# Expert stage of a four-stage attention and feed-forward kernel: rows carry their token numbers, results are scattered tile by tile into the output

## The edit

The rows become 257 words wide: word 256 holds the token's number (4096 in the padding rows). The front stores `x_sb` with the shared expert added, group by group, as `token_base` in DRAM. In the expert loop a tile has four row slots in place of two. GpSimd reads the token numbers from the row slot, gathers the 128 rows of `token_base` into `kept` (numbers above 4095 are skipped), VectorE writes `y` as the sum of the down product and `kept`, where ScalarE copied the product before, and GpSimd scatters `y` straight into the output. The gather-back, the last additions and the eight output stores after the loop are gone. A row slot is loaded again when the scatter of the tile that was in it four tiles before has landed.

```diff
@@ -1466,9 +1466,11 @@
...
-    rows_in = nc.dram_tensor("expert_rows_in", (NE * P, D), F32, kind="Internal").ap()
-    rows_out = nc.dram_tensor("expert_rows_out", (NE * P, D), F32, kind="Internal").ap()
-    out_view = io["out"].rearrange("b s d -> (b s) d").rearrange("(t p) d -> p t d", p=P)
+    RW = D + 1
+    rows_in = nc.dram_tensor("expert_rows_in", (NE * P, RW), F32, kind="Internal").ap()
+    base = nc.dram_tensor("token_base", (T * P, D), F32, kind="Internal").ap()
+    base_view = base.rearrange("(t p) d -> p t d", p=P)
+    out_rows = io["out"].rearrange("b s d -> (b s) d")
...
@@ -1476,13 +1478,14 @@
...
-        routed = sb("d_routed", [P, T, D])
+        routed = sb("d_routed", [P, T, RW])
+        base_out = sem("d_base_out")
...
@@ -1499,7 +1502,8 @@
...
-            zeros = m1.sb("d_zeros", [P, D])
+            zeros = m1.sb("d_zeros", [P, RW])
+            token_no = m1.sb("d_token_no", [P, T], U32)
...
@@ -1538,18 +1542,22 @@
...
+                sp.dma_start(token_no[:, :], io["token_no"].rearrange("(t p) -> p t", p=P), allow_slow_non_contiguous=True).then_inc(s["id_in"], 16)
...
-                sp.wait_ge(s["zeroed"], 1)
+                sp.wait_ge(s["zeroed"], 2)
...
                 for i in range(2):
...
-                    sp.dma_start(dst.rearrange("(n p) d -> p n d", p=P), zeros[:, :].unsqueeze(1).broadcast_to([P, n, D])).then_inc(s["z_in"], 16)
+                    sp.dma_start(dst.rearrange("(n p) d -> p n d", p=P), zeros[:, :].unsqueeze(1).broadcast_to([P, n, RW])).then_inc(s["z_in"], 16)
+                for g in range(G):
+                    sp.wait_ge(s["res_done"], 2 * (g + 1))
+                    sp.dma_start(base_view[:, g * GT:(g + 1) * GT, :], x_sb[:, g * GT:(g + 1) * GT, :]).then_inc(base_out, 16)
...
@@ -1666,7 +1674,10 @@
...
-                dve.memset(zeros[:, :], 0.0).then_inc(s["zeroed"], 1)
+                dve.memset(zeros[:, D:RW].bitcast(U32), T * P).then_inc(s["zeroed"], 1)
+                dve.memset(zeros[:, 0:D], 0.0).then_inc(s["zeroed"], 1)
+                dve.wait_ge(s["id_in"], 16)
+                dve.tensor_copy(routed[:, :, D].bitcast(U32), token_no[:, :]).then_inc(s["id_set"], 1)
...
@@ -1725,7 +1736,7 @@
...
-                            dve.tensor_scalar(routed[:, t, :], x_sb[:, t, :], mv[:, t, 0:1], score[:, bass.ds(t, 1)], ALU.subtract, ALU.mult).then_inc(s["scored"], 1)
+                            dve.tensor_scalar(routed[:, t, 0:D], x_sb[:, t, :], mv[:, t, 0:1], score[:, bass.ds(t, 1)], ALU.subtract, ALU.mult).then_inc(s["scored"], 1)
...
@@ -1816,28 +1827,31 @@
...
                 pool.wait_ge(s["route"], DEST)
                 pool.wait_ge(s["z_in"], 32)
+                pool.wait_ge(s["id_set"], 1)
                 for t in range(T):
                     pool.wait_ge(s["scored"], t + 1)
                     pool.indirect_dma_start(rows_in, bass.IndirectOffsetOnAxis(ap=dest[:, t:t + 1], axis=0), routed[:, t, :], None).then_inc(s["scattered"], 16)
                 pool.wait_ge(s["scattered"], 16 * T)
-        row_in = sb("d_row_in", [P, 2, D])
+        SLOTS = 4
+        row_in = sb("d_row_in", [P, SLOTS, RW])
...
+        kept = sb("d_kept", [P, 2, D])
         y = sb("d_y", [P, 2, D])
...
-        r_in = [sem(f"de_r_in{i}") for i in range(2)]
+        r_in = [sem(f"de_r_in{i}") for i in range(SLOTS)]
+        kept_in = [sem(f"de_kept_in{i}") for i in range(2)]
         y_out = [sem(f"de_y_out{i}") for i in range(2)]
-        y_in = [sem(f"de_y_in{g}") for g in range(G)]
...
-        LOADS = [(NE + 1 - i) // 2 for i in range(2)]
+        LAST = [(NE + 1 - i) // 2 for i in range(2)]
         def real(j):
@@ -1845,38 +1859,41 @@
         def steps(eng, body):
-            first, last = 4, (NE - 3) // 2 * 2
+            first, last = 4, (NE - 3) // 4 * 4
             for j in range(-1, first):
-                body(j, j % 2)
-            with eng.Fori(first // 2, last // 2) as u:
-                body(2 * u, 0)
-                body(2 * u + 1, 1)
+                body(j, j % SLOTS)
+            with eng.Fori(first // 4, last // 4) as u:
+                for i in range(4):
+                    body(4 * u + i, i)
             for j in range(last, NE + 1):
-                body(j, j % 2)
+                body(j, j % SLOTS)
+        def loaded(eng, j, slot):
+            have(eng, r_in[slot], 4 * (j - slot) + 16)
         @block.sync
...
             def load_rows(j, slot):
-                have(sp, s["rT_done"], j - 1)
+                have(sp, s["rT_done"], j - SLOTS + 1)
+                have(sp, y_out[slot % 2], 8 * (j - SLOTS - slot % 2) + 16)
                 sp.dma_start(row_in[:, slot, :], rows_in[bass.ds(j * P, P), :]).then_inc(r_in[slot], 16)
+            load_rows(0, 0)
+            load_rows(1, 1)
             def step(j, slot):
-                if real(j + 1):
-                    load_rows(j + 1, 1 - slot)
+                if real(j + 3):
+                    load_rows(j + 3, (slot + 3) % SLOTS)
             steps(sp, step)
-            for g in range(G):
-                sp.wait_ge(s["res_done"], GT * (g + 1))
-                sp.dma_start(out_view[:, g * GT:(g + 1) * GT, :], x_sb[:, g * GT:(g + 1) * GT, :]).then_inc(s["out_done"], 16)
-            sp.wait_ge(s["out_done"], 16 * G)
...
             def transpose_rows(j, slot):
-                have(pe, r_in[slot], 8 * (j - slot) + 16)
+                loaded(pe, j, slot)
                 have(pe, s["rT_used"], j)
...
@@ -1886,7 +1903,7 @@
                 have(pe, s["rT_used"], j + 1)
                 have(pe, s["h_done"], j - 1)
...
-                    mm = pe.matmul(b_gu[slot][:, :], rT[:, k, :], w_gu[:, bass.ds(e, 1), k, :, :], start=(k == 0), stop=(k == KD - 1))
+                    mm = pe.matmul(b_gu[slot % 2][:, :], rT[:, k, :], w_gu[:, bass.ds(e, 1), k, :, :], start=(k == 0), stop=(k == KD - 1))
...
@@ -1900,7 +1917,7 @@
                 have(pe, s["hT_used"], j + 1)
                 have(pe, s["y_used"], j - 1)
...
-                    mm = pe.matmul(b_y[slot][:, 0:D], hT[:, f, :], w_dn[:, bass.ds(e, 1), f, :], start=(f == 0), stop=(f == KF - 1))
+                    mm = pe.matmul(b_y[slot % 2][:, 0:D], hT[:, f, :], w_dn[:, bass.ds(e, 1), f, :], start=(f == 0), stop=(f == KF - 1))
...
             transpose_rows(0, 0)
@@ -1908,23 +1925,19 @@
             def step(j, slot):
...
                 if real(j - 1):
-                    down(j - 1, 1 - slot, experts % E1)
+                    down(j - 1, (slot + 3) % SLOTS, experts % E1)
                 if real(j + 1):
-                    gate_up(j + 1, 1 - slot, experts // E1)
+                    gate_up(j + 1, (slot + 1) % SLOTS, experts // E1)
                 if real(j):
                     transpose_hidden(j)
                 if real(j + 2):
-                    transpose_rows(j + 2, slot)
+                    transpose_rows(j + 2, (slot + 2) % SLOTS)
             steps(pe, step)
...
             def step(j, slot):
-                if real(j - 1):
-                    have(act, s["y_done"], j)
-                    have(act, y_out[1 - slot], 8 * (j - 1 - (1 - slot)))
-                    act.copy(y[:, 1 - slot, :], b_y[1 - slot][:, 0:D]).then_inc(s["y_used"], 1)
                 if real(j):
...
                     have(act, s["y_done"], j)
@@ -1932,7 +1945,7 @@
                 if real(j + 1):
                     have(act, s["gu_done"], j + 2)
                     have(act, s["h_done"], j + 1)
-                    act.activation(sg[:, :], b_gu[1 - slot][:, 0:F1], ACT.Silu).then_inc(s["silu_done"], 1)
+                    act.activation(sg[:, :], b_gu[(slot + 1) % 2][:, 0:F1], ACT.Silu).then_inc(s["silu_done"], 1)
...
@@ -1943,35 +1956,55 @@
                 have(dve, s["gu_done"], j)
                 dve.tensor_copy(rT[:, :, :].rearrange("p k n -> p (k n)"), b_r[:, 0:KD * P]).then_inc(s["rT_used"], 1)
+            def add_kept(j, slot):
+                have(dve, s["y_done"], j + 1)
+                have(dve, kept_in[slot % 2], 8 * (j - slot % 2) + 16)
+                have(dve, y_out[slot % 2], 8 * (j - slot % 2))
+                dve.tensor_tensor(y[:, slot % 2, :], b_y[slot % 2][:, 0:D], kept[:, slot % 2, :], ALU.add).then_inc(s["y_used"], 1)
+            dve.memset(kept[:, :, :], 0.0).then_inc(s["kept_set"], 1)
             copy_rows(0)
             def step(j, slot):
                 if real(j + 2):
                     copy_rows(j + 2)
+                if real(j - 1):
+                    add_kept(j - 1, (slot + 3) % SLOTS)
                 if real(j + 1):
                     have(dve, s["silu_done"], j + 2)
                     have(dve, s["hT_done"], j + 1)
-                    dve.tensor_tensor(hid[:, :], b_gu[1 - slot][:, F1:2 * F1], sg[:, :], ALU.mult).then_inc(s["h_done"], 1)
+                    dve.tensor_tensor(hid[:, :], b_gu[(slot + 1) % 2][:, F1:2 * F1], sg[:, :], ALU.mult).then_inc(s["h_done"], 1)
             steps(dve, step)
-            for t in range(T):
-                if t % GT == 0:
```

(39 more changed lines are left out.)

## The program it belongs to

```python
xn = layernorm(x)
logits = xn @ router_w                          # 8 experts
expert_idx = argmax(logits)
score = sigmoid(max(logits))
xs = xn * score[:, None]
for e in range(8):
    m = (expert_idx == e)[:, None]
    xe = where(m, xs, 0.0)
    h = silu(xe @ gate_w[e]) * (xe @ up_w[e])   # 256 -> 256
    out = out + where(m, h @ down_w[e], 0.0)
shared = silu(xn @ shared_gate_w) * (xn @ shared_up_w) @ shared_down_w
x = x + out + shared
```

## Baseline

| what | value |
|---|---|
| time, median of 3 runs | 1997.13 us (1996.82 to 2000.54) |
| span of the profiled execution | 1996.9 us |
| TensorE matmul busy, share of the span | 1730.3 us (87%) |
| VectorE / ScalarE / GpSimd busy | 1347.3 / 1178.8 / 913.8 us |
| first row load of the expert loop issued | 1791.57 us |
| last store of the expert loop issued | 1946.06 us |
| 1850 to 1900 us: TensorE busy, granted clock | 43.51 of 50 us, 1.00 |
| 1941 to 1997 us: TensorE busy, granted clock | 3.06 of 56 us, 0.55 |
| 1941 to 1997 us: GpSimd busy, VectorE busy | 32.31 us, 11.95 us |

### One profiled run, no edit

One profiled execution on the slowest core, in us unless ns is written; L12 is line 12 of the kernel. 1 busy time (PEld: TensorE's weight loads), 2 busy tenths in 40 slices (PEclk: granted clock), 3 DMA queues, 4 the chain that ended last, 5 costly groups with the idle time before them and its releaser, 6 DMA issues. The chain is left out here.

```text
span 1996.9 us, 49472 instructions
## 1 busy us (share of the span) xinstructions
PE 1730.3 (87%) x17248; PEld 1428.5 (72%) x17249; DVE 1347.3 (67%) x3073; ACT 1178.8 (59%) x2181; POOL 913.8 (46%) x870
## 2 busy tenths in 40 slices
PE   4788888878999995899999999999999996888880
PEld 3666666655888885788888888888888883674540
DVE  5999999956344445688787888778787873752222
ACT  3777777743232223688888888888888873322220
POOL 2677767723000001566666666666666650251116
PEclk8899999978999998899999999999999998999995
DMA  5000000013000002200000000000000003022215
GB/s 155 7 6 5 5 7 5 3 48 126 1 0 0 0 0 74 70 10 4 8 8 8 8 8 8 8 8 5 7 8 8 9 5 120 21 71 64 71 61 171
DMA packets 62571, 60.31 MB, mean 30 GB/s; under 512 B 11088, under 2 KB 58320, under 8 KB 61872
## 3 DMA queue, kind: packets, MB, share of 16 engines
q1 hardware_dynamic: 57568, 46.03, 7.5%
q0 software_dynamic: 4944, 13.51, 2.0%
HBM read 40.90 MB, written 18.61 MB: 30 GB/s over the span
## 5 line engine op out<-in xcount | busy, mean ns | idle before, releaser
L1417 POOL TENSOR_TENSOR c_qk_p<-c_qk,c_zero 128x512 f16<-128x512 f32 x128 | 133.1, 1040 | 269.9 <-PE c_b_t L1203 146.3
L1298 ACT COPY c_qkT<-c_b_t 128x1024 f16<-128x1024 f16 x256 | 255.6, 999 | 0.0
L1347 DVE TENSOR_REDUCE c_ssq<-c_sq 128x4 f32<-128x512 f32 x256 | 173.5, 684 | 86.0 <-ACT c_sq L1281 82.4
L1241 PEld LDWEIGHTS c_b_out<-c_wm,c_pc 128*128 128x128 f32 x1536 | 198.0, 188 | 19.5 <-DVE c_pc L1376 5.8
L1241 PE MATMUL c_b_out<-c_wm,c_pc 128*128 128x256 f32 x1536 | 203.7, 282 | 5.1 <-DVE c_pc L1376 3.3
L1190 PE MATMUL c_b_q<-c_wq,c_xT 128*128 128x512 f32 x768 | 202.3, 400 | 0.0
L1354 DVE SCALAR_TENSOR_TENSOR c_qk<-c_b_k,c_inv,c_gain 128x128 f32<-128x128 f32 x512 | 144.1, 344 | 83.1 <-ACT c_inv L1288 83.1
L1190 PEld LDWEIGHTS c_b_q<-c_wq,c_xT 128*128 128x128 f32 x768 | 147.3, 192 | 34.8
L1232 PE MATMUL c_b_pc<-c_probT,c_ctx_z 128*128 128x128 f32 x1024 | 147.7, 288 | 9.1 <-issue 5.1
L841 ACT ACTIVATE b_sg<-b_gate 128x512 f32<-128x512 f32 x64 | 38.3, 598 | 192.0 <-PE b_gate L779 191.8
L1419 POOL TENSOR_TENSOR c_qk_p<-c_qk,c_qk_p 128x512 f16<-128x512 f32 x128 | 151.1, 1181 | 0.0
(11 more groups left out here) (288 smaller groups left out, 4509.8 us busy)
## 6 DMA issues: line engine op xcount, KB each, us to landing
d_row_in<-expert_rows_in SPq DMA_DIRECT2D x39, 128.0 KB, 2.0
expert_rows_out<-d_y POOLq DMA_DIRECT2D x39, 128.0 KB, 2.0
x_sb<-in_x SPq DMA_DIRECT2D x4, 1024.0 KB, 8.8
c_ctx_z<-in_ctx SPq DMA_DIRECT2D x64, 64.0 KB, 2.3
out<-x_sb SPq DMA_DIRECT2D x8, 512.0 KB, 3.2
expert_rows_in<-d_zeros SPq DMA_DIRECT2D x1, 2560.0 KB, 17.1
expert_rows_in<-d_zeros SPq DMA_DIRECT2D x1, 2432.0 KB, 10.7
a_ctx<-in_ctx SPq DMA_DIRECT2D x32, 64.0 KB, 1.8
```

The source lines that it names most:

```text
L1241: mm = pe.matmul(b_out[:, 0:D], pc[a][:, h, :], wm[b][:, ch.c * CH + h, :], start=(ch.c == 0 and h == 0 and m == 0), stop=(ch.c == CHUNKS ...
L1298: act.copy(qkT[:, i, :, :, :].rearrange("p a h n -> p (a h n)"), b_t[i][:, :].bitcast(F16)).then_inc(s["t_used"], 1)
L1347: dve.tensor_reduce(ssq[:, i * CH:(i + 1) * CH], sq[:, i, :].rearrange("p (h d) -> p h d", d=HD1), AX.X, ALU.add).then_inc(s["ssq_done"], 1)
L1417: pool.tensor_tensor(high[:, 0], qk[:, 0, :], zero[:, :].broadcast_to([P, CH * HD1]), ALU.add).then_inc(s["q_high"], 1)
```

## Forecast, written ahead of the run

A closed chain through the row slot, about 7.8 us a tile, was to bound the expert loop in place of TensorE's 3.78 us: 1997 - 49 + 140 + 4 = 2092 us, range 2060 to 2145 us.

## Timing with the edit

The edit cost 5.9% of the run time.

| | before | after |
|---|---|---|
| median time | 1998.49 us (1996.82 to 2000.54, 4 runs) | 2117.97 us (2112.63 to 2121.13, 4 runs) |
| span of the profiled execution | 1996.9 us | 2119.3 us |

The change made the kernel slower: the ratio of after to before is 1.0591, with a 95% interval of 1.0578 to 1.0603.

The account below looks back on a forecast made before the run.

Parts of the forecast that it names:

- The links of the trip: Expert loop: addition leads through scatter, load, transposes and copy to the next addition, one whole trip for each tile.
- The size of the trip: Expert loop: one trip per tile takes about 7.8 us in place of 3.78.
- GpSimd's time to begin: GpSimd in the expert loop: 0.30 us to begin, counted in each trip.
- The gather's start and the gap behind it: GpSimd in the expert loop: the gather ahead of the scatter takes 0.97 us and a gap of 0.30.
- The scatter's landing: Expert loop: the scatter to its landing takes 2.4 us of each trip.
- the trip 9.2 us: Expert loop: indirect DMAs slower for their bounds check or queued behind each other, giving about 2142 us.
- The load: Expert loop: the row load into the freed slot takes 2.12 us of each trip.
- From the load's landing to VectorE's copy: Expert loop: 0.84 us from the row load's landing to the start of VectorE's copy.
- How many trips: Expert loop: the longer trip holds for the 35 tiles from the fifth on, adding 140 us.
- What was removed: After the loop: gathering, adding and storing, 49 us, go but for the tail of the last scatter.
- The front: Ahead of the expert loop: longer rows, base stores and token numbers cost 4 us.
- The other side: Expert loop: the trip is no bound, the loop keeps 3.78 us, about 1952 us; chance of faster 0.06.

## Afterwards

### Why the prediction was right

It forecast 2092 us, slower, and 2117.97 us were measured, inside its range of 2060 to 2145 us. The mechanism was the one forecast. The terms of its sum that were off all missed to the same side, and none made good for another: in the profiled runs 15 us in the loop, 7.6 us after it and 4.9 us ahead of it make up the 27 us between 2092 and the span of 2119.3 us.

**The main cause.** A row slot could be loaded again only when the scatter of the tile four before had landed, and VectorE's copy of the rows from that load stood ahead of the next addition, which the next scatter needs. This closed one trip of addition, gather start, scatter, load, transposes and copy for every tile: 8.14 us in place of 3.78, 35 times, 153 us. The chip shows it directly: with eight row slots in place of four and every DMA kept, the kernel took 1959.24 us, 158.7 us less, at about 3.7 us a tile.

**The links of the trip.** The prediction said that the order of the copy and the addition on VectorE made it one trip a tile. With the addition put ahead of the copy alone, the kernel took 2004.94 us, and a tile took 5.09 us, one trip of about 10 us for two tiles. It also counted the start of a gather in every trip; with the scatter put ahead of the gather alone, it took 2053.38 us, 64.6 us less, and the trip fell from 8.14 to 6.31 us.

**The size of the trip.** The prediction put it at 7.8 us and it was 8.12 us in the trip read piece by piece, 8.14 us on average. GpSimd's time to begin was put at 0.30 us, from its gap between two gathers that wait for nothing, and took 0.74 us from the end of the addition. The gather's start and the gap behind it, put at 0.97 and 0.30 us, took 1.03 and 0.30 us. The scatter's landing, put at 2.4 us, took 2.44. So the indirect DMAs, with their bounds check, were not slower by anything like what would have made the trip 9.2 us. The load, put at 2.12, took 2.06, with 0.17 us for SyncE ahead of it, which had no term. From the load's landing to VectorE's copy, put at 0.84 us, it was 0.61 us. The addition starts 0.34 us after the copy does, so that the copy counts 0.34 and not 0.42 us. The mis-sized term is mainly GpSimd's begin, 0.44 us a trip or 15 us in all; the other differences together took 3 us back. For the scatter a rule of the Trainium skill gives nearly the same: "DMA: Bandwidth & Descriptors", section "Anatomy of one DMA — SWDGE (gpsimd) path", fits about 2.0 us plus the bytes over 436 GB/s to a DMA from GpSimd, which would be an estimate of 2.3 us for 128 KB; the trace has 2.44. The same section says that a semaphore fires only when the last byte is confirmed. Here the load of the slot is issued 0.17 us after the scatter's landing and 1.58 us after the end of the 1.03 us that GpSimd spends on it, which agrees.

**How many trips.** It said 35, for the loads of all tiles from the fifth on, and there were 35: the scatters of the first tile and of the 36th start 285.0 us apart, and the last three scatters follow within 6.8 us. Before, the stores of the same two tiles were 132.0 us apart (1804.71 to 1936.67). The difference is 153 us where the prediction had 140. The stretch from the first row load to the last result DMA grew by 155 us; the 2 us left over lie at the two ends of the loop, outside the trips.

**What was removed.** The prediction gave back 49 us for the gathers, additions and stores after the loop. 41.4 us came back: 50.8 us after the last store of the loop became 9.4 us. It assumed that the kernel ends when the last scatter has landed, but the landing is 2.1 us after the start, and the span ends 9.4 us after it. This term was 7.6 us too large, and what fills the 7 us behind the landing stays open.

**The front.** Put at 4 us, it was 8.9 us in the profiled run. Of these, 3.3 us are TensorE's longer wait behind the load of the token numbers. 5.3 us were already there when SyncE issued the first load of the stage; in the other three variants, whose earlier stages are the same, that figure is 1.1 to 1.9 us, so most of it is a difference between runs. The profiled run, at 2121.13 us, was also the slowest of the four.

**The other side.** The prediction's way to a faster kernel was a trip that does not bind, with about 1952 us. It did bind, but with the trip cut by eight slots the kernel took 1959.24 us, 2.1% less than before (1.9 to 2.2%). So removing the work after the loop is worth having; with four slots the trip cost more than three times what the removal gave.

### What to carry to other kernels

When a buffer is freed by a DMA at the end of the pipeline and filled by one at its head, write down the whole way round, through the program order of every engine on it, and count how many tiles one way round covers: its length over that number is a floor for the period, however idle every engine is. The number of slots alone doesn't tell this: four slots gave one tile per trip here, because the rows were used two tiles ahead, the scatter came one behind and the copy stood ahead of the addition; with the addition first, the same four slots gave two. The order of two instructions on an engine with time to spare, the copy and the addition, or the gather and the scatter, was worth 113 and 65 us.

### What the runs showed of the hardware

GpSimd starts later behind a wait when a gather comes first: 0.70 us after the addition for a gather, 0.22 us for a scatter. Both take 1.03 us of GpSimd's time for 128 rows of 1 KB. Why the gather starts later wasn't tested.

The span ends 9.4 us after the start of the last scatter in the profile after, and 9.3 to 9.4 us after it in the three variants (with eight slots 1949.4 to 1958.8), while that scatter lands in about 2.1 us. The profile shows no work of an engine in the rest. Before, the span ended 3.7 us after the issue of the last store, at 1993.16 us, which a plain DMA from SyncE made. What fills the last 7 us stays open.

A load of 4096 single words of 4 bytes, 16 KB, landed in 4.3 us, but the issue of the next DMA on the same queue took 2.69 us in place of 0.42. The Trainium skill, "DMA: Bandwidth & Descriptors", section "Rules for kernel authors", says that a strided last dimension becomes one descriptor per element. The trace agrees: the packets under 512 bytes between 1650 and 1700 us rose from 656 to 4768, by 4112.

TensorE's granted clock was lower where it had less to do. From 1810 to 1940 us it was 1.00 before the change (414 matmuls) and with eight slots (423), 0.90 with the addition put first (302), 0.87 with the scatter put first (251) and 0.75 with the change as made (204). The 0.75 is a mean of stretches at the two levels, 2.4 and 1.2 GHz: it was 0.50 from 1899.4 to 1903.0 us, 1.00 from 1903.8 to 1908.0 us, behind that stretch in which TensorE was busy throughout, and 0.50 again from 1912 to 1916 us, behind 4 us in which TensorE was busy for 0.18 us. Each gate and up matmul took 853 ns on average in place of 606. Of TensorE's work only the two row transposes of a tile lie on the trip (281 to 352 ns each on average), so by this estimate the lower clock cost a trip about 0.14 us.
